# Three chunks of the edge weight loaded from GpSimd's queue in a graph kernel on eight cores

**Profiler page.** How to read it: one execution, slowest core, us unless ns; L and a number is a source line. 1 busy time by engine, 2 the same in 40 slices (tenths; PEclk the granted TensorE clock), 3 DMA queues, 4 the chain that set the end, 5 groups by cost and what they waited for, 6 DMA issues and landing times.

```text
span 295.9 us, 4751 instructions; the slowest of 8 cores (293.4 to 295.9 us)
## 1 busy us (share of the span) xinstructions
PE 288.1 (97%) x1677; PEld 253.5 (86%) x1677; DVE 192.9 (65%) x555; ACT 133.2 (45%) x287; POOL 82.5 (28%) x91
## 2 busy tenths in 40 slices
PE   7999999999999999999999999999999999999992
PEld 5589888888888888888888888898989898999991
DVE  5875686768669654766762333783658687787665
ACT  3541323224324636444431347447353635366664
POOL 3400021121130339945720027441104031311102
PEclk9988999999999999999999999999999999999998
DMA  7999799700400400404431000000000000001113
GB/s 179 288 289 196 171 222 143 256 5 1 142 0 2 142 0 2 144 4 140 143 95 49 0 0 2 0 2 1 0 2 1 2 0 0 2 0 39 71 65 116
DMA packets 14222, 21.57 MB, mean 73 GB/s; under 512 B 3428, under 2 KB 4212, under 8 KB 14198
## 3 DMA queue, kind: packets, MB, share of 16 engines
q1 hardware_dynamic: 14050, 21.15, 26.8%
q10 hardware_dynamic: 148, 0.11, 0.1%
HBM read 18.90 MB, written 2.10 MB: 71 GB/s over the span
## 4 chain that ended last, share of the span: by engine, by line
PE 92%; DVE 2%; ACT 2%; DMA 1%; issue 1%; POOLq 0%; POOL 0%; SPq 0%; DVEq 0%
PE bank L454 59%; PE bank L684 8%; PE bank L589 7%; PE bank L469 6%; PE bank L659 4%; PE bank L706 2%; PE bank L448 2%; PE bank L502 1%; DMA raw<-in_L_gnn_Wk_dram 1%; PE bank L478 1%; DVE xs L1424 1%; ACT xs L868 1%; DVE cols L1143 0%; PE bank L554 0%; ACT prod L1003 0%
## 5 line engine op out<-in xcount | busy, mean ns | idle before, releaser
L454 PE MATMUL bank<-w_hop_q_v_qk,featT 128*128 128x320 f32 (+1 forms) x288 | 58.7, 350 | 0.2 <-DVE xs L1424 0.2
L454 PEld LDWEIGHTS bank<-w_hop_q_v_qk,featT 128*128 128x128 f32 x288 | 46.3, 191 | 4.2 <-issue 0.4
L454 PE MATMUL bank<-w_hop_edge_gcn,featT 128*128 128x256 f32 (+2 forms) x288 | 48.7, 325 | 0.0
L454 PE MATMUL bank<-w_gcn_v,featT 128*128 128x512 f32 x192 | 47.4, 396 | 0.0
L454 PEld LDWEIGHTS bank<-w_hop_edge_gcn,featT 128*128 128x128 f32 x288 | 42.3, 195 | 3.9
L402 POOL TENSOR_TENSOR cols<-cols 128x1 f32<-128x1 f32 x32 | 18.0, 563 | 95.5 <-DVE cols L1150 89.7
L454 PEld LDWEIGHTS bank<-w_gcn_v,featT 128*128 128x128 f32 x192 | 35.1, 188 | 6.8
L1130 DVE TENSOR_TENSOR featT<-bank,featT 128x512 fp32r<-128x512 f32 x32 | 22.0, 688 | 28.6 <-ACT featT L851 28.5
L851 ACT ACTIVATE nodes<-bank 128x512 fp32r<-128x512 f32 (+1 forms) x25 | 14.5, 579 | 44.2 <-DVE cols L1180 16.4
L868 ACT ACTIVATE xs<-xs,cols 128x512 f32<-128x512 f32 (+1 forms) x32 | 25.2, 800 | 19.6 <-DVE cols L1155 19.6
L851 ACT ACTIVATE featT<-bank 128x512 fp32r<-128x512 f32 x32 | 18.9, 591 | 13.8 <-PE bank L589 12.0
(11 more groups left out here) (141 smaller groups left out, 437.1 us busy)
## 6 DMA issues: line engine op xcount, KB each, us to landing
raw<-in_L_gnn_Wk_dram SPq DMA_DIRECT2D x12, 256.0 KB, 6.5
raw<-in_L_gnn_W_dram SPq DMA_DIRECT2D x12, 256.0 KB, 5.6
xT_raw<-in_xT_dram SPq DMA_DIRECT2D x8, 256.0 KB, 5.4
xs<-in_x_dram SPq DMA_DIRECT2D x8, 256.0 KB, 6.4
out_dram<-xs SPq DMA_DIRECT2D x7, 256.0 KB, 2.1
raw<-in_L_gnn_Wv_dram SPq DMA_DIRECT2D x4, 256.0 KB, 6.4
raw<-in_L_gnn_Wq_w_dram SPq DMA_DIRECT2D x4, 256.0 KB, 3.6
raw<-in_L_gnn_Wk_w_dram SPq DMA_DIRECT2D x4, 256.0 KB, 3.6
```

What stands on the lines that cost most here:

```text
L454: last = mm(dst, featT[:, f % IN_FLIGHT, a, c, :], w[:, b, c, cols], start=c == 0 and i == 0, stop=stop and c == C - 1 and i == 2)
```

**Starting point.**

| what | value |
|---|---|
| time, median of 3 runs | 296.93 us (296.4 to 297.71) |
| the profiled execution's own time | 297.66 us |
| its span, slowest core (core 1) | 295.9 us; the cores 293.4 to 295.9 us |
| mean granted TensorE clock of the cores | 0.985 to 0.997 |
| TensorE matmul busy | 288.1 us, 97% |
| TensorE weight loads busy | 253.5 us, 86% |
| VectorE busy | 192.9 us, 65% |
| ScalarE busy | 133.2 us, 45% |
| GpSimd busy | 82.5 us, 28% |
| share of TensorE in the chain that ended last | 92% |
| DMA share in the chain that ended last | 1% |
| DMA queue q1 (hardware) | 14050 packets, 21.15 MB |

**Computes.**

```python
# layer 0, for each graph: X is 64 x 512, A is 64 x 64
Xw = X @ Wv + bv                      # Wv is "the edge weight": it is used only through sj and si
sj = Xw @ aw[:d, 0]; si = Xw @ aw[d:, 0]
e = leaky_relu(sj[:, None, :] + si[:, :, None] + ab[0], 0.2)
alpha = A * exp(e)
T = alpha / (alpha.sum(-1) + 1e-12)
H = 0; Xk = X
for k in range(3):                    # hops 0, 1, 2
    H = H + Xk @ Wk[k] + bk[k]
    Xk = T @ Xk
x = layernorm(x + relu(H))
# layer 1: three steps x = A @ (x @ W) + b with relu between; layer 2: attention weighted by A;
# layer 3: one gate per node; each with residual and layer norm
```

**Patch.** SyncE no longer issues the edge weight's chunks 0 to 2 between hop 1's chunks. GpSimd issues them, ahead of its first subtraction, after it has waited until ScalarE has read pair 1's features (`x0T_hi` at 2). Chunk 3 of the edge weight stays with SyncE, behind hop 2's chunks. Buffers, semaphores and all arithmetic stay as they are.

```diff
             for c in range(C - 1):
                 load_chunk(HOP1, c)
-                load_chunk(EDGE, c)
             load_chunk(HOP1, C - 1)
             load(HOP2)
             load_chunk(EDGE, C - 1)
...
+            pool.wait_ge(s["x0T_hi"], 2)
+            for c in range(C - 1):
+                nc.gpsimd.dma_start(raw[matrices[EDGE][1]][:, c, :], matrices[EDGE][0].rearrange("(c p) n -> p c n", p=P)[:, c, :]) \
+                    .then_inc(s_raw[matrices[EDGE][1]][c], 16)
             for c in range(C - 1):
                 low_chunk(HOP1, c)
```

**Effect.** The changed kernel took 301.28 us as the median of seven executions, against 296.93 us. The change makes the kernel 1.2% slower, about 3.6 us.

The account below looks back on a forecast made before the run. The prediction took TensorE to set the end where the change acts, with no transfer on the path to shorten. Its sum was 0 removed and 0 added, giving 296.9 us, range 295.7 to 298.3.

Parts of the forecast that it names:

- nothing to gain: TensorE, from 4.95 us without waiting for loads, takes hop 1's last three chunks behind its own work; earlier chunks save 0.
- the slower case: GpSimd's transfers served behind SyncE's, chunk 2 near 20 us, hop 1's last chunk and hop 2 slip: 298.8 us; slower 0.19.
- the room for it, 3.7 us: On VectorE before hop 1's last chunk: edge chunk 2 may come 2.0 + 1.7 = 3.7 us later at no cost.
- GpSimd's issues fit into GpSimd's idle time: GpSimd stood idle 7.79 us before its first subtraction, so the three added issues fit in.
- a fixed cost of a second queue: Some fixed cost of GpSimd's second queue, on top of the slip, within 298.8 us; no size of its own.

**Why the prediction was wrong.**

The prediction was no change, 296.9 us with a range from 295.7 to 298.3 us; measured were 301.28 us as a median and a ratio of 1.012 (1.0094 to 1.0147) to the kernel before.

**Main cause.** The edge weight's chunks 0 to 2 land 3.5 to 4.1 us later in the mean of the cores (chunk 2 at 19.9 instead of 15.6 us on core 2, the slowest of the changed kernel), because GpSimd issues them about 3 us later and they then stand behind hop 1's and part of hop 2's chunks. VectorE takes them in program order ahead of the low part (the fp32 remainder) of hop 1's last chunk, so TensorE pauses before that chunk, by 2.16 us in the mean of the cores and 3.79 us on the slowest, and on five cores the clock of the next matmuls is lower as well. With one number changed, so that GpSimd issues the same chunks from the same queue about 4 us earlier, the kernel took 296.59 us, as before (1.0008, 0.9991 to 1.0025). With all loads on SyncE and the edge chunks put behind two of hop 2's chunks it took 300.67 us (1.0144, 1.0109 to 1.0179).

**Right: nothing to gain.** The forecast said that TensorE has no wait for a load after 5 us, so that earlier chunks of hop 1 save nothing. The last of them landed at 13.8 instead of 15.7 us in the mean of the cores, the first at 10.9 as against 10.8 us, and TensorE began the stretch of hop 1's last three chunks at 15.9 us, where it had begun it at 15.5 us. By the Trainium skill, "Trainium Kernel Development and Optimization", section "Key Constraints", issuing from several queues saves only the issue time of one. The trace agrees: SyncE was done with its first round of issues at 10.4 instead of 12.0 us on core 2, and the last of this round's chunks landed no earlier, at 20.0 us in the mean of the cores against 19.6 us.

**Right in the main: the way of the slower case.** The rival named in the forecast was that GpSimd's transfers start late and are served behind SyncE's, chunk 2 lands about 5 us later, near 20 us, and hop 1's last chunk and hop 2 slip on VectorE. That is what happened, but for the service: it was in turn with SyncE's, a chunk issued by GpSimd at 8.62 us landing at 16.5 us, ahead of one issued by SyncE at 8.47 us, which landed at 18.7 us. Chunk 2 landed at 19.9 us on core 2, 4.3 us later than before, and at 18.4 us in the mean of the cores. It was given 298.8 us and, with all else that could be slower, a chance of 0.19.

**Wrong, the failed step: that chunk 2's lateness would stay within the room for it, 3.7 us.** The forecast had TensorE ahead of hop 1's last chunk wait for nothing if chunk 2 came up to 3.7 us later; chunk 2 came 3.5 us later in the mean of the cores, and TensorE waited 2.16 us in the mean. This step had two faults, of which the second weighs more.

First, the lateness was never worked out, though the profile before had it. ScalarE's copy of pair 1's features, which GpSimd waits for, ended at 7.72 us, 2.2 us after SyncE issued edge chunk 0, and SyncE, rid of three issues of 0.4 to 0.8 us each, would about then have put out hop 1's four chunks and begun on hop 2's. The forecast checked that GpSimd's issues fit into GpSimd's idle time, which they did, and worked out no time of landing; "near 20 us" was written for the slower case alone.

Second, the room was read on the slowest core alone, and it was by far the roomiest there. The room is VectorE's idle time before hop 1's last low part, plus the time from its end to the matmuls that need it, the last 6 of the 18 on hop 1's last three chunks. In the kernel before that is 2.02 + 1.76 = 3.8 us on core 1, but on core 2, from its timeline,

```profile
15.29 4.73 PE L454 MATMUL bank<-w_hop_q_v_qk,featT 128*128 128x512 f32 x18
...
17.22 0.69 DVE L1130 TENSOR_TENSOR w_hop_q_v_qk<-raw,w_hop_q_v_qk 128x512 fp32r<-128x512 f32 x1
```

the low part ends at 17.91 us and is needed at 15.29 + 12/18 x 4.73 = 18.44 us, with no idle time before it: 0.5 us. Chunk 2 landed 4.3 us later on this core, and 4.3 less 0.5 is the pause of 3.8 us that it had. The other six cores had 0.6 to 2.0 us by the same reading. Core 1 was roomy because its TensorE was late: its broadcast of the edge vectors took 3.41 us where six of the others took 1.88 us. That is a matter of the single execution: in the changed kernel's the late cores were 0 and 4, which began the 18 matmuls at 17.3 and 17.4 us and paused 0 and 1.46 us, while core 1 began them at 15.40 us and paused 3.34 us. A change that delays VectorE finds no room on the early cores, and one of them becomes the slowest: core 2 went from 293.6 to 299.5 us.

**Mis-sized: the price of the slower case.** 298.8 us held 1.9 us for the slip and a fixed cost of a second queue. The slip on the slowest core was 3.79 us, and the granted clock was 0.50 of full speed behind it, so that the six matmuls on hop 1's last chunk took 2.90 us, where they took 1.62 us on cores that kept the full clock, and hop 2's 36 matmuls 5.92 instead of 5.00 us: 2.2 us more in all. A fixed cost of the second queue was not found: 0.08%, within -0.09 to 0.25%, in the kernel in which GpSimd issued early.

**What is shown and what is not.** That the way runs through VectorE's order is shown twice: with the edge products of these chunks left out the kernel took 295.61 us (0.997, 0.9956 to 0.9985), and with hop 1's last and all of hop 2's low parts made by GpSimd, nothing left out, 297.92 us (1.0044, 1.002 to 1.0068). How much of the loss is the clock was not isolated. Reading the six matmuls alone gives 0.7 us of the 3.1 us mean, and reading the slowest core 2.2 of its 6.0 us; the kernel before had a lowered clock too, 0.81 on six of its eight cores for some 15 us from 12 to 15 us on. Nor is it shown that the pause lowers the clock: with the edge chunks behind two of hop 2's, one core paused 3.39 us and kept the clock at 1.00. And the kernel with the edge chunks right behind hop 1's, 0.5% slower, had waits ahead of hop 1's first chunk as well, so its 0.5% is not the edge chunks' alone. With the larger shift (1.4%) two cores had such waits, of 0.4 and 0.8 us, and the core that then paused longest, 4.36 us, had none.

**What to carry to other kernels.**

Moving a load to an idle queue moves it in the one stream that all queues share. Price it by when the data lands (the time of issue under its new wait, plus the backlog that the other queue puts out meanwhile) and by what else the consuming engine does in program order behind that data, not by whether the issuing engine has time. And read the slack on every core: the slowest core is the late one, and shows more room for delays than the cores that will overtake it.

**What the runs showed of the hardware beyond that.**

- Three 256 KB transfers cost GpSimd 1.78 us of issuing, 0.54 to 0.71 us each, and took 7.8 to 10.0 us from issue to landing on core 2 when issued at 8.6 us, but 5.8 to 7.8 us when issued from 4.6 us on (core 3 of the run in which GpSimd issued earlier). The later issued, with more under way, took longer; and of two issued within 0.15 us, GpSimd's first took 7.8 us and SyncE's, which had more ahead of it in its own queue, 10.2 us.
- Pauses of TensorE of 2.28 to 3.79 us were followed by the 1.2 GHz level on the changed kernel's cores 1, 2, 3 and 7 (six matmuls in 2.90 us), and one of 1.89 us on core 5 too (2.45 us); after 1.46 and 1.56 us on cores 4 and 6 they were not (1.63 and 1.62 us). But the length of the pause does not settle it: with the edge chunks behind two of hop 2's, 4.36 us on core 3 were followed by that level (2.90 us), and 3.39 us on core 2 and 2.28 us on core 5 were not (1.62 and 1.63 us, clock 1.00).
- A lowered clock came without any pause too: in the kernel before, the granted clock of six cores was 0.81 for some 15 us, and six matmuls of hop 1 took 1.75 us there, where they took 1.52 us on cores 2 and 3 at 1.00.
